# Opening loads, VectorE norms, interleaved state products, eight row buffers and resident base tiles in a two-layer kernel on eight cores

## The diff under test

Eight parts: (1) the opening requests eight x blocks at once, the other eight behind the gate and fold weights; (2) the root of the first norm moves from ScalarE (a square root and a reciprocal on VectorE, two blocks at a time) to three Newton steps on VectorE, mostly four blocks at a time; (3) the state products, the gating and the output product of layer 0 are interleaved block by block, with four PSUM banks in the first quarter and the state chain cut into pieces that work in place; (4) twelve casts of expert weights move into that stage, xta is reloaded in two halves from GpSimd's queue; (5) two xn1 buffers, stored from ScalarE's queue; (6) four scan inputs vsc and eight xz buffers, four of them loaded after the last scan; (7) eight row buffers xg, gathered eight blocks ahead and requested before the weights, of which w2 is requested one block later; (8) sixteen resident base tiles bt, twelve of them requested during the last three expert blocks, and six sets of gathered rows in the tail in place of three.

```diff
-        vsc = [sb(f"vsc{i}", 112 + 8 * i, 2048, F32) for i in range(2)]
-        xz = [sb(f"xz{i}", 160.5 + 4 * i, 1024, F32) for i in range(4)]
+        vsc = [sb(f"vsc{i}", (112, 120, 96, 104)[i], 2048, F32) for i in range(4)]
+        xz = [sb(f"xz{i}", 112 + 4 * i if i < 4 else 144.5 + 4 * i, 1024, F32) for i in range(8)]
-        xg = [sb(f"xg{i}", 24 + 2 * i, 1024) for i in range(4)]
+        xg = [sb(f"xg{i}", 24 + 2 * i if i < 4 else 144 + 2 * i, 1024) for i in range(8)]
-        rw = [[sb(f"rw{i}_{j}", 8 * i + 2 * j, 1024) for j in range(4)] for i in range(3)]
-        bt = [sb(f"bt{i}", 152 + 4 * i if i < 2 else 188.5 + 4 * (i - 2), 1024, F32) for i in range(4)]
+        rw = [[sb(f"rw{i}_{j}", (32, 40, 48, 96, 104, 112)[i] + 2 * j, 1024) for j in range(4)] for i in range(6)]
+        bt = [sb(f"bt{i}", 4 * i if i < 8 else 96 + 4 * i, 1024, F32) for i in range(16)]
...
-                for blk in range(4):
+                for blk in range(8):
                     x_load(blk)
-                e.wait_ge(wgl[1].s, wgl[1].at(0))
-                for blk in range(4, 8):
+                e.wait_ge(wgl[3].s, wgl[3].at(0))
+                for blk in range(8, 12):
                     x_load(blk)
-                e.wait_ge(wul[0].s, wul[0].at(0))
-                for blk in range(8, 16):
+                e.wait_ge(wul[1].s, wul[1].at(0))
+                for blk in range(12, 16):
                     x_load(blk)
...
-                    if n == 1:
-                        e.wait_ge(xbs.s, xbs.at(0))
-                        e.wait_ge(pe.s, pe.at("z2", NU - 1, 0))
-                        xal.up(e.dma_start(out=xta[:, :], in_=xtd[:, :]), 0)
...
-                    e.wait_ge(ac.s, ac.at("xn1", n))
-                    xns.up(e.dma_start(out=xn1d[n * 128:(n + 1) * 128, :], in_=xn1[:, :]), n)
...
+                e.wait_ge(dv.s, dv.at("scan", 7))
                 for blk in range(4):
                     xz_load(blk)
+                e.wait_ge(pe.s, pe.at("inv"))
+                for blk in range(4, 8):
+                    xz_load(blk)
                 for blk in range(16):
...
-                    if blk + 4 < 16:
-                        xz_load(blk + 4)
+                    if 1 <= blk and blk + 7 < 16:
+                        xz_load(blk + 7)
...
+                    if n == NB - 3:
+                        for blk in range(6):
+                            bt_load(blk)
+                    if n == NB - 2:
+                        for blk in range(8, 14):
+                            bt_load(blk)
+                e.wait_ge(pe.s, pe.at("xgt", NB - 1))
+                for blk in (6, 7, 14, 15):
+                    bt_load(blk)
                 for blk in range(16):
                     e.wait_ge(dv.s, dv.at("out", blk, 1))
-                    ots[blk % 4].up(e.dma_start(out=out[blk * 128:(blk + 1) * 128, :], in_=bt[blk % 4][:, :]), blk)
-                    if blk >= 1 and blk + 3 < 16:
-                        bt_load(blk + 3)
+                    ots.up(e.dma_start(out=out[blk * 128:(blk + 1) * 128, :], in_=bt[blk][:, :]), blk)
...
                 for n in range(NB):
+                    if n + 8 < NB:
+                        rows_in(n + 8)
                     if n + 4 < NB:
-                        weights(n + 4)
-                        rows_in(n + 4)
+                        weights13(n + 4)
+                    if 1 <= n and n + 3 < NB:
+                        weights2(n + 3)
...
-                def root(p):
-                    st = lnst[:, p * 32:(p + 1) * 32].rearrange("p (a b) -> p a b", a=2)
-                    e.wait_ge(dv.s, dv.at("ag", 2 * p + 1))
-                    ac.up(e.activation(st[:, :, 14:15], st[:, :, 13:14], AF.Sqrt, bias=vec[:, EPS:EPS + 1]), "root", p)
...
+                    for i in range(3):
+                        settle()
+                        dv.up(e.scalar_tensor_tensor(t, y, -0.5, y, OP.mult, OP.mult), "n1", b0, i)
+                        settle()
+                        dv.up(e.tensor_tensor(t, t, v, OP.mult), "n2", b0, i)
+                        settle()
+                        dv.up(e.scalar_tensor_tensor(y, t, 1.5, y, OP.add, OP.mult), "n3", b0, i)
...
-                from_states(0)
-                logits0()
-                from_states(1)
-                for blk in range(4):
+                for ec in range(8):
+                    from_states(0, (ec,))
+                    logits0(2 * ec)
+                    logits0(2 * ec + 1)
+                for blk in range(16):
                     out0(blk)
...
+                    if blk < 12:
+                        from_states(blk // 4 + 1, (2 * (blk % 4), 2 * (blk % 4) + 1))
```

More of the change, by code:

```diff
@@ L192, in emit_program @@
         xf = [sb(f"xf{i}", 188.5 + 4 * i, 1024, F32) for i in range(2)]
-        xn1 = sb("xn1", 196.5, 1024)
+        xn1 = [sb(f"xn1_{i}", 182.5 + 14 * i, 1024) for i in range(2)]
         lns1 = [sb(f"lns1_{i}", 180.5 + 0.125 * i, 16, F32) for i in range(2)]
@@ L286, in emit_program @@
         cbl = sig("cb_landed", 16)
-        xzl = sigs("xz_landed", 4)
-        bss = sigs("base_stored", 4)
+        xzl = sigs("xz_landed", 8)
+        bss = sigs("base_stored", 8)
         w13l = sigs("w13_landed", 4)
         w2l = sigs("w2_landed", 4)
-        xgl = sigs("xg_landed", 4)
+        xgl = sigs("xg_landed", 8)
         yds = sigs("y_stored", 3)
         cwl = sig("cw_landed", 16)
-        rwl = [sigs(f"rw{i}_landed", 4) for i in range(3)]
-        btl = sigs("base_landed", 4)
-        ots = sigs("out_stored", 4)
+        rwl = [sigs(f"rw{i}_landed", 4) for i in range(6)]
+        btl = sigs("base_landed", 16)
+        ots = sig("out_stored", 16)
         BDT, ALG, DSK, LLM, BBI, PIX, EPS = 0, 1, 2, 10, 18, 26, 27
@@ L465, in _ @@
                 e.wait_ge(xl[1].s, xl[1].at("ln", 1))
-                for j in range(4):
-                    quarter(wgl, wgt, dI["wgt"], j)
+                quarter(wgl, wgt, dI["wgt"], 0)
+                quarter(wgl, wgt, dI["wgt"], 1)
+                quarter(wgl, wgt, dI["wgt"], 2)
+                quarter(wgl, wgt, dI["wgt"], 3)
                 cast_load(wsl, wst[:, :], dI["wst"], 0)
@@ L492, in _ @@
                 done = 0
+                for tb in range(12):
+                    e.wait_ge(dv.s, dv.at("xa", tb, 1))
+                    cast_expert(done)
+                    done += 1
                 for g in range(2):
@@ L512, in _ @@
                     for blk in range(8):
-                        e.wait_ge(pe.s, pe.at("down", 8 * g + blk, 0))
-                        if g == 1 and blk == 0:
+                        n = 8 * g + blk
+                        e.wait_ge(pe.s, pe.at("down", n, 0))
+                        if g == 0 and blk in (0, 1):
+                            e.wait_ge(xbs.s, xbs.at(0))
+                            xal.up(e.dma_start(out=xta[:, blk * 4096:(blk + 1) * 4096],
+                                               in_=xtd[:, blk * 4096:(blk + 1) * 4096]), blk)
+                        elif g == 1 and blk == 0:
                             e.wait_ge(dv.s, dv.at("zl", 1))
@@ L517, in _ @@
                                 quarter(bwl, bw, dI["bw"], j)
[L518 to L521, removed]
+                        elif g == 0 or blk >= 3:
+                            cast_expert(done)
+                            done += 1
                 e.wait_ge(pe.s, pe.at("down", 15, 1))
@@ L536, in _, with index @@
                     done += 1
-                def weights(n):
-                    b, ln = n % LANES * LROWS + n // LANES, n % LANES
+                e.wait_ge(dv.s, dv.at("scan", 7))
+                for j in range(4):
+                    cast_load(s2l, ws2[:, j * 2048:(j + 1) * 2048], dI["ws2"][:, j * 2048:(j + 1) * 2048], j)
+                def index(n):
+                    b = n % LANES * LROWS + n // LANES
+                    return bass.IndirectOffsetOnAxis(ap=widx[:, b:b + 1], axis=0)
@@ L655, in _ @@
                     ac.up(e.activation(fold[:, j * 512:(j + 1) * 512], PS[4 + j][:, :], AF.Copy), "fold", j)
[L656 to L660, removed]
-                for blk in range(12, 16):
-                    norm(blk)
-                state(2)
-                state(3)
+                norm(8)
+                norm(9)
+                state_a(0)
+                norm(10)
+                state_a(1)
+                norm(11)
+                state_b(0)
+                state_b(1)
+                gate(2, range(6))
+                norm(12)
+                norm(13)
+                gate(2, range(6, 8))
+                norm(14)
+                norm(15)
+                state_a(2)
+                state_a(3)
+                state_b(2)
+                state_b(3)
                 gate(3, range(8))
@@ L748, in y_out @@
                     ac.up(e.activation(ye[n % 3][:, 0:512], PS[6][:, :], AF.Copy, scale=wrow[:, b:b + 1]), "ye", n)
+                for i in (2, 3):
+                    e.wait_ge(bss[i].s, bss[i].at(8 + i))
```

(77 more changed lines are left out.)

286 lines of the change are left out of this document (141 added, 145 removed).

## The program it belongs to

```python
x = L0_attn_x                                   # (8, 2048, 1024), one row of 8 per core
xn = _layernorm(x)
# state model of layer 0
u, gate = jnp.split(xn @ W_in.T, 2, axis=-1)
b_t  = u @ W_state.T                            # 128 states
dt_t = jnp.minimum(softplus(u @ W_dt.T + b_dt), 10.0)
decay = jnp.clip(jnp.exp(-dt_t * rate), 0.0, 1.0)
h = decay * h + (1 - decay) * b_t               # scan over time
attn0 = ((h @ W_C.T) * silu(gate) + xn * D) @ W_out.T
# dense FFN of layer 0 (4096 wide) with top-2 low-rank experts A1,B1,A3,B3,A2,B2
x = x + attn0 + ffn0(xn)
# layer 1
xn = _layernorm(x)
h = lam * h + (1 - lam) * (xn @ b_w.T + b_b)    # scan over time
attn1 = h @ c_w.T + c_b
scores = softmax(xn @ gate_w.T)                 # 16 experts, 4 groups, top 2 groups, top 4
y = sum of w_e * ((silu(xn @ w1[e]) * (xn @ w3[e])) @ w2[e]) over the 4 chosen experts
z = (silu(xn @ ws1) * (xn @ ws3)) @ ws2         # shared expert
x = x + attn1 + y + z
```

## The kernel as it stood

| | |
|---|---|
| time before | 2165.51 us median of 3 runs (2163.16 to 2335.49) |
| profiled execution | 2157.4 us, span 2155.8 us on the slowest core (2131.2 to 2155.8) |
| PE busy | 1883.7 us, 87% |
| DVE / ACT / POOL busy | 907.6 / 408.4 / 490.7 us |
| chain that ended last | PE 70%, DMA 17%, DVE 5%, issue 4% |

### Profiler output for the unedited kernel

One profiled execution on the slowest core, in us unless ns is written; L12 is line 12 of the kernel. 1 busy time (PEld: TensorE's weight loads), 2 busy tenths in 40 slices (PEclk: granted clock), 3 DMA queues, 4 the chain that ended last, 5 costly groups with the idle time before them and its releaser, 6 DMA issues.

```text
span 2155.8 us, 28798 instructions; the slowest of 8 cores (2131.2 to 2155.8 us)
## 1 busy us (share of the span) xinstructions
PE 1883.7 (87%) x9387; PEld 883.7 (41%) x9569; DVE 907.6 (42%) x1639; ACT 408.4 (19%) x622; POOL 490.7 (23%) x619
## 2 busy tenths in 40 slices
PE   4777899999897899999999889955988789989987
PEld 2433344444344344444444334422444344434432
DVE  3246555455521355555522874312333333334312
ACT  4430022222201122222111321000111111212100
POOL 1000012121200011111101200233444434434264
PEclk8888999999998999999999999988999989999999
DMA  9453479999987558778658990378465554454288
GB/s 207 100 123 110 140 117 135 125 135 133 131 157 151 135 98 127 121 116 127 98 158 152 149 131 5 98 263 282 129 205 201 189 187 138 147 176 134 82 269 316
DMA packets 122223, 323.26 MB, mean 150 GB/s; under 512 B 38368, under 2 KB 38752, under 8 KB 117216
## 3 DMA queue, kind: packets, MB, share of 16 engines
q0 software_dynamic: 77040, 211.47, 51.9%
q1 hardware_dynamic: 45040, 109.94, 15.2%
HBM read 570.41 MB, written 113.25 MB: 317 GB/s over the span
## 4 chain that ended last, share of the span: by engine, by line
PE 70%; DMA 17%; DVE 5%; issue 4%; ACT 1%; POOL 1%; another core or an unknown queue 0%; SPq 0%; DVEq 0%; POOLq 0%; ACTq 0%
PE ps L1323 65%; DMA xg<-xn1d,inv 7%; DMA based<-xz 4%; PE ps L1327 2%; PE ps L1715 2%; DMA strm<-strm 1%; DMA xn1d<-xn 1%; DMA xt<-x 1%; DMA wds<-wd 1%; DVE ht L1068 1%; PE ps L1737 1%; DVE sg L858 1%; DMA xz<-x1d 0%; DMA wgts<-wgt 0%; PE ps L1567 0%
## 5 line engine op out<-in xcount | busy, mean ns | idle before, releaser
L1323 PE MATMUL ps<-xta,strm 128*128 128x512 bf16 x2007 | 485.4, 382 | 14.6 <-DVE dx L944 6.6
L1323 PE MATMUL ps<-w13s,xgt 128*128 128x512 bf16 x1253 | 315.7, 397 | 4.9 <-DMA w13s<-w13d,widx 2.1
L1323 PEld LDWEIGHTS ps<-xta,strm 128*128 128x128 bf16 x2048 | 201.2, 98 | 258.5 <-issue 21.9
L992 DVE TENSOR_TENSOR qt<-ps,wbc 128x512 bf16<-128x512 f32 x256 | 177.0, 692 | 206.4 <-PE ps L1327 154.1
L694 ACT ACTIVATE sil<-ps 128x512 bf16<-128x512 f32 x256 | 152.9, 597 | 464.2 <-PE ps L1327 256.1
L1323 PE MATMUL ps<-wds,act 128*128 128x512 bf16 x998 | 228.1, 384 | 6.8 <-DMA wds<-wd 5.0
L486 POOL DMA_DIRECT2D strm<-strm x128 | 68.0, 537 | 701.6 <-PE ps L1323 639.1
L1323 PEld LDWEIGHTS ps<-w13s,xgt 128*128 128x128 bf16 x1280 | 123.1, 101 | 128.5 <-issue 23.4
L1323 PE MATMUL ps<-w2s,aet 128*128 128x512 bf16 x614 | 153.9, 387 | 2.8 <-DVE aet L1307 1.4
L1323 PEld LDWEIGHTS ps<-wds,act 128*128 128x128 bf16 x1024 | 99.9, 99 | 123.5 <-issue 11.0
L549 POOL DMA_INDIRECT w2s<-w2d,widx x80 | 79.3, 991 | 259.3 <-PE ps L1737 247.5
(11 more groups left out here) (231 smaller groups left out, 2013.7 us busy)
## 6 DMA issues: line engine op xcount, KB each, us to landing
strm<-strm POOLq DMA_DIRECT2D x128, 304.0 KB, 7.1
w13d<-w POOLq DMA_DIRECT2D x64, 512.0 KB, 9.8
yd<-ye SPq DMA_DIRECT2D x80, 256.0 KB
xt<-x SPq DMA_DIRECT2D x32, 512.0 KB, 11.4
w2d<-w POOLq DMA_DIRECT2D x32, 512.0 KB, 30.3
xad<-xt SPq DMA_DIRECT2D x16, 512.0 KB, 2.8
xf<-xad SPq DMA_DIRECT2D x16, 512.0 KB, 5.9
wds<-wd POOLq DMA_DIRECT2D x32, 256.0 KB, 12.8
```

What stands on the lines that cost most here:

```text
L992: dv.up(e.tensor_tensor(qt[s][:, :], PS[2 + b][:, :], wbc[s][:, t], OP.mult), f"q{s + 1}", u, g)
L1323: return e.matmul(dst, lhsT, rhs, start=start, stop=stop)
```

## Measured

Faster: a run takes 5.4% less time than it did.

The changed kernel takes 2045.38 us (median of 4 runs, 2043.01 to 2069.23) beside 2171.76 us of the kernel before on the same chip: ratio 0.9462, 95% interval 0.9382 to 0.9542. An execution can fall into a slower state, in which the cores of one die show a lower granted clock; ratios use the others alone, and all three times of one experiment (rows ahead but behind the weights) and three of the five of another (three sets of rows) are of that kind. The profiled execution took 2043.81 us, its span is 2042.2 us on core 1 (1993.6 to 2042.2 over the cores).

The account below looks back on a forecast made before the run. The prediction took TensorE to bound the kernel (1883.7 us busy of 2155.8). Terms 40 + 25 + 12 + 12 + 10 + 4 = 103 us, less 8, gave 2165.5 - 95, about 2070 us; range 2040 to 2108, 8 in 10.

Parts of the forecast that it names:

- Expert stage: Expert stage: gathers requested eight blocks ahead and before the weights take 40 us off 56.5 us of TensorE's waits for rows.
- Base stage: Base stage: eight buffers, four filled early, break the store and reload loop behind TensorE's idle time, for 25 us.
- the bytes stay: Base stage: the bytes to move are unchanged and the stretch already moved 285 GB/s, so 25 us are taken.
- Opening: Opening: TensorE idle 28.5 us of the first 50; gain for the second four x blocks and in the norms, 12 us.
- more x at once only delays the gate weights: Opening: with a DMA share of 0.95, requesting more x at once only delays the gate weights.
- Output stage of the first state model: Output stage of the first state model: interleaving removes gating waits and some idle time around them, 12 us.
- interleaving removes most of the 16.6 us of waits for the gating: Output stage of the first state model: interleaving cuts most of TensorE's 16.6 us gating waits and some around, 12 us.
- Tail: Tail: 15 us of 56 are idle at 317 GB/s; moving base loads ahead of it gains 10 us.
- 6 MB of base loads move ahead of the tail, 10 us: Tail: 6 of 8 MB of base loads move ahead, 19 us at 317 GB/s; 10 taken, as they collide with expert blocks.
- Norm and scan buffers: Second norm and scan: the extra buffers around them gain 4 us.
- waits that move: Whole kernel: 8 us taken off the summed gains for waits that move to other causes.

## Afterwards

### Why the prediction came out as it did

The forecast was 2070 us with a range of 2040 to 2108, and 2045.4 us was measured, 5.4% less than before. The main cause is that the gathers of expert rows are requested eight blocks ahead in place of four: the expert stage fell from 559.7 to 480.8 us in the mean of the cores. With the four-block requests put back in the changed kernel it took 557.5 us, and with the new requests alone in the kernel before it took 480.8 us and the whole kernel 3.4% less.

**Expert stage: right in the mechanism, too small by half.** The forecast took 40 us off, out of 56.5 us of waits for rows, and left the rest for waits on weights. Measured were 79. Two things failed. Nearly all the idle time went, on core 3 from 62.6 to 8.3 us, with only 4.3 us of waits for weights. And idle time alone was priced: where the engine no longer stopped, its granted clock rose from 0.95 to 0.99, and the same 2881 matmuls took 472.6 us in place of 496.3. This is 24 us that no row of waits shows. The Trainium skill, page "TensorE: Matmul & The Clock Gate", Part 1, has the array's clock gated by how busy it has been, at 1.2 or 2.4 GHz; the clock of this stage agrees in direction. Two reasons had been given together, eight blocks of lead and the place ahead of the weights: with the rows requested eight blocks ahead but behind the weights the stage took 486.9 us, so the lead is worth 71 us and the place, with the later request for w2, 6.

**Base stage: right in size, its cause not isolated.** 25 us were taken for eight buffers, 28.0 were measured, and TensorE's waits for the base additions fell from 27.2 us to 5.8, each on the slowest core. The stretch moved 311 GB/s after on core 1 with a DMA share of 0.94, so the forecast's caution that the bytes stay was apt. No run took this part away by itself; with the expert requests alone the stage stayed at 100.7 us, which leaves it to the other parts.

**Opening: mis-sized, 12 us forecast and 35.7 measured up to the first output product.** The step "more x at once only delays the gate weights" failed: with the old order of x loads the changed kernel's opening took 149.7 us, so the order is worth 11.4. Of the other 24.3 us, 7.5 are not won in the opening at all: they lie behind the first state product, where work moved or was interleaved. The remaining 16.8 us are the step that was overlooked. The wait that the forecast read, TensorE for normalized blocks, was the end of a loop between two in-order engines: VectorE stood 46.2 us in 8 waits (one of 23.4) for a root that ScalarE would compute only behind its gate activations. With Newton steps VectorE needs no answer, and no such wait is left. Here too the clock is part of the gain: up to the first state product TensorE did the same work (512 and 513 matmul records on core 1) in 92.1 us in place of 102.0, at 0.97 in place of 0.86, and its idle time fell from 53.8 to 35.4 us. The table loads of ScalarE up to the first output product fell from 13 to 6 on core 1. The Trainium skill, page "ScalarE: Activation LUTs", section "What ACT_TABLE_LOAD costs", gives about 1283 ns for one load; this trace agrees with a mean of 1283 ns, so the seven loads are 9.0 us of ScalarE's time. That the norms carry the 16.8 us is argued from the waits, since no run put them back, and how these divide between the loop and the loads was not tried.

**Output stage of the first state model: wrong side.** 12 us were to be gained by interleaving, and the stage grew from 97.8 to 119.9 us; with the state products counted in on both sides, so that the work is equal, from 116.1 to 130.7. The step that failed is a term left out: the twelve casts of expert weights that the change puts there were not priced, 12 MB read and 6 MB written beside the x loads and stores. With the casts put late, behind the down products of the dense FFN, the stage took 93.4 us, and with the state products 104.2: the casts cost 26 us, and the interleaving with what goes with it is worth 12, the forecast's number. But not by its step, "interleaving removes most of the 16.6 us of waits for the gating": with the casts late core 1 still waited 16.9 us for the gating, beside 16.0 before, in 4 waits in place of 23. What fell on that core were its waits for the routing masks and weights of the first layer, from 8.3 us to 0.2, and the time of the matmuls, from 88.9 us to 84.0; that the 12 came out is luck. The casts are work that must be done somewhere: with them late the dense FFN took 897.1 us in place of 883.8. The stores of the stage took 7.2 us to land with the casts and 3.2 without. The Trainium skill, page "DMA: Bandwidth & Descriptors", section "Queues, rings and completion order", says that a DMA engine takes packets in turn from the queues that have work; the longer landings agree.

**Tail: wrong side on the cores that count.** The step "6 MB of base loads move ahead of the tail, 10 us" holds on one die and fails on the other, and the slowest core is the metric. On the die with the shorter tail it took 115.8 us before (cores 0 to 3) and 107.2 after (cores 4 to 7), on the die with the longer one 121.1 before (cores 4 to 7) and 138.3 after (cores 0 to 3): 9 us gained there and 17 lost here. Two things stand in its place. The last store of expert rows waits behind the base loads on the same queue: from its issue to the first gather pass 13.7 to 16.7 us, and 2.8 to 2.9 on every core before, and TensorE then waits 10.0 to 13.1 us for the first rows on all eight cores, where it did not wait before. With the expert requests alone changed, which leaves the old base loads, it is 2.8 to 2.9 us too; no run moved the base loads alone. And on the cores of one die the semaphore rise that answers to TensorE's matmuls came 12.9 to 25.9 us after the last of them had started, while up to 24 gathers were in flight; with three sets of rows in the tail, 12 in flight, it came 3.2 to 7.3 us after. But that run's two comparable times, 2051.2 and 2054.5 us, are not below the changed kernel's: its long tail is 129.3 us, and the smaller lead costs the other four cores 5 us. Why one die is struck stays open. Which one went with the chip in the experiments, whatever the kernel: cores 4 to 7 in all four on one chip, cores 0 to 3 in both on the other. In the profiles of the kernels before and after it was cores 4 to 7 before and cores 0 to 3 after.

**Norm and scan buffers: 4 us forecast.** The scan stage gained 2.6 us and the shared stage lost 5.2, so the step failed. On core 1 TensorE's waits for scan inputs fell from 15.3 to 2.8 us, as four buffers should do, but waits for the routing took their place: one of 10.9 us for the selection in the scan stage, and one of 4.6 in the shared stage in place of 1.0. The 10.7 us of the dense FFN were not forecast; most are owed to the casts that left it, since with them behind its down products the stage took 897.1 us beside 894.5 before. Nothing shows a gain from the buffers of the second norm.

So the total, 95 us forecast and 113.6 us measured between the slowest cores of the two profiles, was nearer than its terms, and that is luck. Too small were the expert stage by 39 us, the opening by 16 and the base stage by 3, and the 11 of the dense FFN were not forecast. Too large were the output stage by 27 us, the long tail by 27, and the scan and shared stages by 7; 8 us had been taken off besides, for waits that move.

### What to carry to other kernels

When a wait is removed from a stage that TensorE bounds, price the clock too: compare the busy time of the same matmuls at the two granted clocks, not the idle time alone. When stages of two kernels are compared, cut them where the work on both sides is the same. For a wait on another engine, ask what that engine stood behind; an in-order engine that waits for a small answer from another in-order engine costs more than the answer. A transfer moved to a quieter stretch must be priced against that stretch's own stores and loads, and a store that others wait for should not be queued behind a burst of loads that nobody needs yet.

### What the runs showed of the hardware

A rise of TensorE's semaphore can come long after its matmuls have started: on core 1 of the changed kernel matmuls started at 1928.83 to 1930.34 us, and the rises came at 1956.20 and 1956.26. The longest such gap in the tail was 3.2 to 7.3 us with 12 gathers in flight in three kernels and 12.9 to 31.5 us with 24 in flight on 19 cores of 20 in five, always on the four cores of one die; on the other four it was at most 0.6 us. Whether the matmuls finish late or their signal comes late, and what holds it, is not shown.
